# The last attention stage of a graph network: normalisation, edge ReLU and logits change their places in a step

## The diff under test

ScalarE's `final_norm(k + 2)` moves from the head of a step to behind `project_hi`, and `final_edges(k + 1)` moves ahead of `h_hi(k + 2)`. VectorE makes the logits of a group ahead of the low part of the next group's transposed h. TensorE waits for `elu_done` where it waited for `agg_read`, and that semaphore is dropped.

```diff
--- before.py
+++ after.py
@@ -221,7 +221,6 @@
         next8_done = sem("next8_done")
         kept_done = sem("kept_done")
         neg_part = sem("neg_part")
-        agg_read = sem("agg_read")
         elu_done = sem("elu_done")
         neg_added = sem("neg_added")
         out_ready = sem("out_ready")
@@ -758,9 +757,8 @@
                                                scale=neg_inv[:, c:c + 1])
                 ins.then_inc(neg_part, 1)
                 for c in range(TILES):
-                    ins = nc.scalar.activation(elu_pos[:, c, :], agg_ps[:, c, :], ACT.Relu,
-                                               scale=row_inv[:, c:c + 1])
-                ins.then_inc(agg_read, 1)
+                    nc.scalar.activation(elu_pos[:, c, :], agg_ps[:, c, :], ACT.Relu,
+                                         scale=row_inv[:, c:c + 1])
                 act.wait_ge(neg_part, d + 1)
                 nc.scalar.activation(elu_neg, elu_neg, ACT.Exp, scale=-1.0).then_inc(elu_done, 1)
 
@@ -782,20 +780,19 @@
 
             def final_step(k, p):
                 more = not (isinstance(k, int) and k == GROUPS - 1)
-                two_more = not (isinstance(k, int) and k + 2 >= GROUPS)
-                if two_more:
-                    final_norm(k + 2)
                 exps(UNITS + k, weight, 1.0)
                 if not (isinstance(k, int) and k == 0):
                     elu_parts(k - 1)
                 if more:
                     project_hi(k + 1, 1 - p)
+                two_more = not (isinstance(k, int) and k + 2 >= GROUPS)
+                if two_more:
+                    final_norm(k + 2)
                 transposed_hi(UNITS + k, pt_ps)
-                if two_more:
-                    act.wait_ge(scores_done, UNITS + k + 2)
-                    h_hi(k + 2, UNITS)
                 if more:
                     final_edges(k + 1)
+                if two_more:
+                    h_hi(k + 2, UNITS)
 
             act.wait_ge(wo_loaded, 2 * DMA)
             act.wait_ge(agg_done, UNITS)
@@ -807,9 +804,8 @@
             h_hi(0, UNITS)
             final_norm(1)
             project_hi(0, 0)
-            act.wait_ge(scores_done, UNITS + 1)
+            final_edges(0)
             h_hi(1, UNITS)
-            final_edges(0)
             act.wait_ge(x1_done, GROUPS - 1)
             final_steps(act, final_step)
             elu_parts(GROUPS - 1)
@@ -1001,7 +997,7 @@
                     project(k + 1)
                     final_scores(k + 1, 1 - p)
                 if not (isinstance(k, int) and k == 0):
-                    pe.wait_ge(agg_read, k)
+                    pe.wait_ge(elu_done, k)
                 transpose_prob(UNITS + k, (kept_done, k + 1), pt_ps, weight)
                 if not (isinstance(k, int) and k + 2 >= GROUPS):
                     transpose_h((relu_done, GROUPS + k + 3))
@@ -1432,9 +1428,9 @@
             def final_step(k, p):
                 u = UNITS + k
                 more = not (isinstance(k, int) and k == GROUPS - 1)
+                final_logits(k)
                 if more:
                     h_low(u + 1)
-                final_logits(k)
                 top_eight(k)
                 replace_top(k)
                 keep_top(k)
```

## What the kernel has to compute

```python
h = jnp.maximum(_layernorm(x, axis=-1), 0.0)
x = x + _L1_gnn_ref(h, adj, L1_gnn_W, L1_gnn_a)

def _L1_gnn_ref(h, adj, W, a):
    Wh = jnp.einsum('bnf,fo->bno', h, W)
    a1, a2 = (a[:F_out, 0], a[F_out:, 0])
    e = (Wh @ a1)[:, :, None] + (Wh @ a2)[:, None, :]
    e = jnp.where(e > 0, e, ALPHA * e)
    e = jnp.where(adj > 0, e, NEG_INF)
    attention = jax.nn.softmax(e, axis=2)
    kth = jax.lax.top_k(attention, 16)[0][:, :, -1:]
    attention = jnp.where(attention < kth, 0.0, attention)
    return jax.nn.elu(jnp.einsum('bij,bjo->bio', attention, Wh))
```

## The kernel as it stood

| | before |
|---|---|
| median of 3 runs | 1671.73 us |
| lowest and highest | 1671.68 and 1674.56 us |
| the profiled execution's own time | 1671.73 us |
| its span in the profile | 1669.8 us |
| TensorE (PE) busy | 1582.7 us, 95% |
| VectorE (DVE) busy | 1383.3 us, 83% |
| ScalarE (ACT) busy | 1227.1 us, 73% |
| GpSimd (POOL) busy | 881.7 us, 53% |
| granted TensorE clock, mean | 0.984 |

### One profiled run, no edit

One profiled execution on the slowest core, in us unless ns is written; L12 is line 12 of the kernel. 1 busy time (PEld: TensorE's weight loads), 2 busy tenths in 40 slices (PEclk: granted clock), 3 DMA queues, 4 the chain that ended last, 5 costly groups with the idle time before them and its releaser, 6 DMA issues.

```text
span 1669.8 us, 35626 instructions
## 1 busy us (share of the span) xinstructions
PE 1582.7 (95%) x10736; PEld 1453.6 (87%) x10752; DVE 1383.3 (83%) x4027; ACT 1227.1 (73%) x2441; POOL 881.7 (53%) x728
## 2 busy tenths in 40 slices
PE   3699999999999999999999999999999999999994
PEld 3699999999999999999999989898989898888883
DVE  6689898989887888787878788888888866888885
ACT  2687878787877777777777777777777765777774
POOL 2355555555554545454545455666666666444553
PEclk9799999999999999999999999999999999999997
DMA  5210101010101000000000110101010101112211
GB/s 174 92 62 31 63 31 63 31 63 6 45 7 39 6 13 6 13 6 13 6 13 6 58 45 19 38 19 38 19 38 19 38 14 51 64 63 75 75 51 38
DMA packets 54505, 64.75 MB, mean 39 GB/s; under 512 B 2624, under 2 KB 47168, under 8 KB 54336
## 3 DMA queue, kind: packets, MB, share of 16 engines
q1 hardware_dynamic: 54464, 64.25, 11.7%
HBM read 51.66 MB, written 12.58 MB: 38 GB/s over the span
## 4 chain that ended last, share of the span: by engine, by line
PE 70%; DVE 16%; ACT 6%; issue 5%; DVEq 1%; POOL 1%; DMA 0%; POOLq 0%; SPq 0%; ACTq 0%
PE y_ps L825 11%; PE y_ps L823 11%; PE y_ps L824 11%; PE z_ps L823 7%; PE z_ps L824 7%; PE z_ps L825 7%; PE s_ps L823 3%; DVE pt_lo L1167 3%; PE s_ps L825 3%; PE s_ps L824 3%; PE z_ps L867 3%; DVE stats L1037 2%; DVE relu_stats L1066 2%; ACT w_raw L639 2%; ACT vec L757 1%
## 5 line engine op out<-in xcount | busy, mean ns | idle before, releaser
L823 PE MATMUL y_ps<-w_hi,gt_hi 128*128 128x256 f32 x1536 | 439.6, 286 | 0.0
L824 PE MATMUL y_ps<-w_lo,gt_hi 128*128 128x256 f32 x1536 | 435.6, 284 | 0.0
L825 PE MATMUL y_ps<-w_hi,gt_lo 128*128 128x256 f32 x1536 | 435.5, 284 | 0.0
L672 ACT ACTIVATE z_ps<-z_ps,b_col 128x512 f32<-128x512 f32 x384 | 254.2, 662 | 171.0 <-PE z_ps L825 155.5
L823 PE MATMUL z_ps<-ht_hi,w_hi 128*128 128x512 f32 x768 | 305.2, 397 | 11.6 <-DVE ht_lo L1196 10.6
L824 PE MATMUL z_ps<-ht_lo,w_hi 128*128 128x512 f32 x768 | 300.8, 392 | 0.0
L825 PE MATMUL z_ps<-ht_hi,w_lo 128*128 128x512 f32 x768 | 299.6, 390 | 0.0
L824 PEld LDWEIGHTS y_ps<-w_lo,gt_hi 128*128 128x128 f32 x1536 | 295.7, 192 | 1.9
L823 PEld LDWEIGHTS y_ps<-w_hi,gt_hi 128*128 128x128 f32 x1536 | 295.6, 192 | 1.9
L825 PEld LDWEIGHTS y_ps<-w_hi,gt_lo 128*128 128x128 f32 x1536 | 295.5, 192 | 0.0
L488 POOL TENSOR_TENSOR h_bias<-h,vec 128x1024 f32 (+1 forms) x48 | 115.2, 2401 | 331.7 <-DVE neg_max L1159 281.3
(11 more groups left out here) (123 smaller groups left out, 3755.9 us busy)
## 6 DMA issues: line engine op xcount, KB each, us to landing
h_bias<-in_adj SPq DMA_DIRECT2D x19, 512.0 KB, 3.5
state<-in_x SPq DMA_DIRECT2D x16, 512.0 KB, 3.6
mask<-mask_store SPq DMA_DIRECT2D x32, 256.0 KB, 2.7
w_raw<-in_x SPq DMA_DIRECT2D x16, 512.0 KB, 3.5
out_x<-state SPq DMA_DIRECT2D x16, 512.0 KB, 3.0
w_raw<-in_adj SPq DMA_DIRECT2D x13, 512.0 KB, 4.4
w_raw<-in_w SPq DMA_DIRECT2D x12, 512.0 KB, 4.6
mask_store<-mask SPq DMA_DIRECT2D x16, 256.0 KB, 4.1
```

The costliest lines, as they stand in the source:

```text
L672: nc.scalar.activation(z_ps[:, f % RING, :], z_ps[:, f % RING, :], ACT.Gelu, bias=b1_col[:, bass.ds(l * FB + f, 1)]).then_inc(g_done, 1)
L823: nc.tensor.matmul(out_ap, l_hi, r_hi, start=(first and n == 0), stop=False)
L824: nc.tensor.matmul(out_ap, l_hi, r_lo, start=False, stop=False)
L825: ins = nc.tensor.matmul(out_ap, l_lo, r_hi, start=False, stop=(last and n == len(pairs) - 1))
```

## On the chip

Run time went up by 1.2%.

| | before | after |
|---|---|---|
| median (4 runs each) | 1672.13 us | 1691.59 us |
| lowest to highest | 1671.68 to 1674.56 us | 1690.03 to 1694.31 us |
| span of the profiled execution | 1669.8 us | 1690.3 us |
| mean granted TensorE clock in it | 0.984 | 0.982 |
| first softmax activation of step 1 to that of step 14 | 197.8 us | 217.5 us |

The ratio of the times is 1.0115, with a 95% interval of 1.0098 to 1.0133: slower, by 19.5 us.

The account below looks back on a forecast made before the run. The prediction took a ring of VectorE, ScalarE and GpSimd to bound the last stage's sixteen 15.2 us steps. Steps 19 us, last step about 1 and entry 0.3 summed to +20 us: 1692 us, between 1683 and 1703.

Parts of the forecast that it names:

- The normalisation leaves a free gap for the path: Last stage, ScalarE: normalisation of group k+2, costing nothing before, goes behind the projection copy; TensorE transposes h 2.9 us later.
- 0.97 us comes back: Last stage, ScalarE: the ReLU on the scores now runs ahead of the copies ht_hi, which gives 0.97 us back.
- Only what passes VectorE's old restart counts: Last stage: the ReLU ends at 1520.2 instead of 1518.2, 1.4 us past VectorE's present restart at about 1518.8.
- VectorE's logits and its low part of h swap places and save nothing: Last stage, VectorE: ht_lo and logits merely swap places, both stay ahead of the row maxima, and save nothing.
- A step costs 1.45 us more, 19 us in all: Last stage, steps 1 to 13: the moved normalisation stands behind ELU parts, costing 13 x 1.45 = 19 us.
- TensorE's wait for the ELU's Exp: Last stage, first transposes: about 1 us more, hidden under the same delay except in the last step, adding about 1 us.
- The entry into the last stage costs 0.3 us: Entry of the last stage: it adds 0.3 us to the kernel's time.
- The rival forecast: Last stage: TensorE makes up the delay before GpSimd frees VectorE at 1518.8; time stays near 1671 us; no-change chance 0.05.

## Looking back

### Why the prediction was right, and where its terms were off

The change makes the kernel 19.5 us slower (1672.13 to 1691.59 us), and the forecast was 20 us slower, 1692. The main cause is that ScalarE's normalisation of the group after next moved from a gap in which it cost nothing to a place ahead of work that TensorE, ScalarE and VectorE wait for in turn. With the normalisation alone put back, and all other parts of the change kept, the kernel took 1671.45 us, a ratio of 0.9992 to the kernel before.

- **The normalisation leaves a free gap for the path. Right.** Before, it ran behind ScalarE's ReLU of the scores, with 2.8 us of idleness left before the next softmax. After, it ends 8.85 us into the step, and TensorE's transposes of h begin 8.90 us into it, in place of 5.96. TensorE sits idle 1.8 us for it in each of 13 steps. The forecast had 2.94 us for that shift, and 2.94 us it was.
- **0.97 us comes back, because the ReLU of the scores runs ahead of ScalarE's copies of h. Right in size.** The ReLU ends 12.40 us into the step after and 10.46 before: 1.94 us, and 2.94 - 0.97 is 1.97. For the step's length this swap did nothing, though: with the normalisation moved alone, and the copies still ahead of the ReLU, a step at full clock took 16.52 us, against 16.48 with the whole change. There, VectorE makes the low part of h ahead of the logits, in time in which it would have waited for the later ReLU.
- **Only what passes VectorE's old restart counts. Right, and shown.** The ReLU had slack, since VectorE was held until a 128 x 4 negation ended together with GpSimd's addition. With the negation put on ScalarE in the kernel before, the kernel took 1653.87 us and a step 13.9 us in place of 15.2. The ReLU had ended 0.63 us before the negation did. VectorE's restart moved from 11.01 to 12.43 us into the step, 1.42 us, so about 0.5 us of the 1.94 was hidden.
- **VectorE's logits and its low part of h swap places and save nothing. Wrong, by 0.19 us a step.** With the normalisation back in its place, and all else changed, a step took 15.04 us, not 15.23. With the low part between the logits and the row maxima, the maxima no longer wait for the instruction in front of them: they began 0.08 us before its end, and before the change 0.10 us behind the end of the logits. No run swapped the two alone.
- **A step costs 1.45 us more, 19 us in all. Too much.** A step without a clock dip got 1.26 us longer (13 steps: 16.4 us). The restart moved by the 1.42 us measured above, and the 0.19 us of the swap come off it.
- **TensorE's wait for the ELU's Exp, in place of the read of the aggregation, is hidden but for the last step. Right; the last step cost 1.5 us, not 1.** With this wait changed alone, a step stayed at 15.23 us, though TensorE idled about 1.1 us in it. The end of the kernel, from the last softmax on, grew from 26.4 to 27.9 us, in that run as with the whole change. Of that, 0.96 us is the wait, and the rest is the last aggregation at a lower granted clock (24 matmuls: 5.49 us busy at 0.51, against 4.90 us at 0.60).
- **The entry into the last stage costs 0.3 us. Near: 0.45.** From ScalarE's last projection copy ahead of the stage to the softmax of step 1 it took 21.04 us before and 21.49 after. With the whole change but for the normalisation it took 21.35, with the normalisation alone moved 21.15. The granted clock of step 0 differed as well (0.98 before, 0.95 after), so these tenths are not split further. In the profiled execution step 1 still began 0.67 us earlier than before, because it was 1.12 us ahead at that copy already, in code that is the same: from 940 to 950 us it was granted a clock of 1.00, and the kernel before 0.83. That is the difference of two executions, and no gain of the change.
- **What was not foreseen: the clock.** In two of 13 steps the granted clock fell to 0.50, the level of 1.2 GHz, behind TensorE's wait of 1.83 us, and each took 1.64 us more: 3.3 us. With the normalisation moved alone the wait is 2.2 to 2.8 us, the clock fell in 12 of 13 steps, and the kernel took 1708.48 us.

The sum, from the spans of the two profiled executions: -1.1 ahead of the last stage, +0.45 at the entry, +16.4 for 13 longer steps, +3.3 for the clock, +1.5 at the end, which makes 20.5 us (1669.8 to 1690.3). So the mechanism was right, but that the forecast of 20 us came so near is in part luck, as its misses nearly cancel: 2.6 us too much for the steps, and the 1.1 us that this execution was ahead, against 3.3 us of clock, 0.5 at the end and 0.15 at the entry that it lacked.

The rival forecast, that TensorE would make up the delay before GpSimd's addition releases VectorE, failed: VectorE was ready 11.07 us into the step and waited 1.36 us for the ReLU.

On the hold of VectorE, the page "SBUF — State Buffer" of the Trainium skill (section "SBUF: two separate sides") says that VectorE and GpSimd share one pair of ports, which one of them holds for a whole instruction while the other is blocked, if VectorE's instruction is in a mode that uses both ports or has two inputs in SBUF. The traces agree for the negation: it ended within 0.04 us of GpSimd's addition in the kernel before, in the changed one and in the three others that have it on VectorE, whether it lasted 2.05 us (before) or 0.28 us (after). A subtraction that reads PSUM ran beside the same addition unhindered (1.29 us for its two halves).

### What to carry to other kernels

An operation that sits in an engine's idle time is free only there: before it is moved, read who waits for its output, and when it will end in the new place. Its own duration is not the delay: here an operation of 2.07 us made TensorE's transposes start 2.94 us later. Then follow the delay to the engine that closes the loop, and compare it with what that engine waits for anyway, since only the excess lengthens a step. And look at tiny instructions that last far longer than their size: here one of 2.05 us on 512 numbers hid a gain of 18 us, and moving it to an engine that was idle gave it.

### What the runs showed of the hardware

- Short waits of TensorE in an otherwise full step can cost more than their own length. With a wait of 1.83 us in each step the clock fell in 2 of 13 steps (1.64 us each), and with one of 2.2 to 2.8 us in 12 of 13 (1.1 to 2.1 us each). It fell in none of the 13 in the kernel before, with waits of at most 0.64 us, with the wait for the Exp alone, of up to 1.2 us, and with the whole change but for the normalisation, with waits of up to 1.3 us. Why the same wait has this effect in one step and not in the next is not shown. The page "TensorE: Matmul & The Clock Gate" of the Trainium skill (section "What's actually happening") says that the lower clock is the default, which activity lifts; the trace agrees, with 0.50 granted behind the idle wait and 1.00 before it.
- A VectorE instruction on 128 x 4 elements took 2.05 us beside GpSimd's 128 x 1024 addition, and 0.28 us in the changed kernel, where it began only 0.25 us before that addition's end. Reciprocals of the same size took 0.17 us.
- On VectorE the row maxima started 0.10 us behind the end of the instruction in front of them when they read its result (the logits), and 0.08 us before its end when it was another (the low part of h).
